# New step lengths for the merge of two pairs of tiles in layers 1 to 3 of a token network

### What does this kernel compute?

```python
h = tokens(patches)
h = h + L0_attn(ln(h)); h = h + L0_experts(ln(h))     # layer 0
h = h + L1_attn(ln(h)); h = h + L1_experts(ln(h))     # wide attention, then a narrow one, top 2 of 8
h = h + L2_attn(ln(h)); h = h + L2_experts(ln(h))     # softmax mixed with a positional softmax, top 4 of 16
h = h + L3_attn(ln(h)); h = h + L3_experts(ln(h))     # decayed linear attention and a gated MLP, top 2 of 8

# layer 2's attention
q, k = split(x @ w_qk.T);  a = softmax(q k^T * scale);  g = sigmoid(gating)
attn = (1 - g) * a + g * pos_score;  attn = attn / attn.sum(-1)
y = (attn @ (x @ w_v.T)) @ w_proj.T + b_proj
```

### What does the change do?

The table of lengths has new values for 20 steps and one step more (`xr`); a step that is not in it counts 1. Nothing else is changed: the same instructions, data and waits are there, and what can differ is the order of the steps on each engine.

```diff
-LENGTH = {"wide_q": 10, "wq_cp": 5, "wide_k": 10, "wk_cp": 6, "wide_v": 10, "wv_cp": 4, "S": 13, "sm_scale": 2,
-          "sm_max": 2, "sm_sub": 2, "sm_exp": 2, "sm_sum": 2, "px": 6, "vb": 5, "pn": 3, "pc": 2, "oc": 2, "oc0": 2, "oc1": 2, "pt": 5, "pc0": 2, "pt2": 3, "pc2": 2,
-          "av": 13, "o_tr": 4, "o_cp": 4, "wide_out": 8, "qkT": 11, "v": 3, "kx": 6, "proj": 3, "lat": 2, "big": 8,
-          "big_cp": 4, "yg": 8, "ff1": 24, "ff_m": 2, "ff2": 7, "mix_a": 3, "mix_b": 3, "m_sum": 3, "r_cos": 4, "P_m": 2}
+LENGTH = {"wide_q": 10, "wq_cp": 5, "wide_k": 10, "wk_cp": 6, "wide_v": 10, "wv_cp": 4, "S": 14, "sm_scale": 4,
+          "sm_max": 4, "sm_sub": 4, "sm_exp": 4, "sm_sum": 4, "px": 6, "vb": 7, "pn": 4, "pc": 4, "oc": 4, "oc0": 4, "oc1": 4, "pt": 5, "pc0": 2, "pt2": 3, "pc2": 2,
+          "av": 8, "o_tr": 4, "o_cp": 4, "wide_out": 8, "qkT": 14, "v": 12, "kx": 11, "proj": 10, "lat": 2, "big": 8,
+          "big_cp": 4, "yg": 8, "ff1": 34, "ff_m": 2, "ff2": 12, "mix_a": 4, "mix_b": 4, "m_sum": 4, "xr": 4, "r_cos": 4, "P_m": 2}
```

### What does the profiler show before the change?

The page is one execution under the profiler, slowest core; times in us unless marked ns, Lnnn a source line. Parts: engine busy times, 40 slices in busy tenths (PEclk is TensorE's granted clock), DMA queues, the critical chain, the costliest instruction groups (busy, mean ns, idle before and its releaser), DMA issues. The chain is left out here.

```text
span 4657.7 us, 60546 instructions
## 1 busy us (share of the span) xinstructions
PE 3320.0 (71%) x19444; PEld 2831.9 (61%) x19444; DVE 2496.0 (54%) x7017; ACT 1549.4 (33%) x3890; POOL 1030.9 (22%) x1308
## 2 busy tenths in 40 slices
PE   5666656654759999998686776658946676666792
PEld 3425344342758888888685555548846666666792
DVE  5464645743664555554454444437854444443683
ACT  3242423422542323332331222215633333333450
POOL 2231322411010211211001333320032232322005
PEclk7666766765887889898787666659976556566896
DMA  5315040000530000000220000005520000000552
GB/s 206 116 40 190 0 156 3 12 9 19 155 108 7 16 11 14 16 7 10 73 74 18 20 20 19 19 24 165 165 72 10 10 18 9 18 10 12 156 180 70
DMA packets 187471, 262.71 MB, mean 56 GB/s; under 512 B 62521, under 2 KB 140407, under 8 KB 187130
## 3 DMA queue, kind: packets, MB, share of 16 engines
q1 hardware_dynamic: 128858, 220.54, 14.8%
q0 software_dynamic: 58368, 39.21, 3.7%
HBM read 140.04 MB, written 118.77 MB: 56 GB/s over the span
## 5 line engine op out<-in xcount | busy, mean ns | idle before, releaser
L1086 PE MATMUL L0ps<-L0t_kv,c_bmask 111*111 111x444 f32 x440 | 309.8, 852 | 168.8 <-POOL L0t_kv L1023 168.6
L1023 POOL TENSOR_TENSOR L0t_kv<-L0t_P,L0t_small 111x444 f32<-111x444 f32 x220 | 244.6, 1132 | 437.1 <-DVE L0t_small L835 437.1
L1086 PEld LDWEIGHTS L0ps<-L0t_kv,c_bmask 111*111 111x111 f32 x440 | 101.3, 258 | 371.8 <-POOL L0t_kv L1023 353.4
L827 DVE TENSOR_TENSOR L0t_kv<-L0t_P,L0t_vb 111x444 f32<-111x444 f32 x220 | 188.1, 864 | 110.4 <-ACT L0t_vb L990 109.1
L987 ACT ACTIVATE L0t_vb<-L0ps 111x444 f32<-111x444 f32 x220 | 118.4, 538 | 232.9 <-PE L0ps L1086 231.4
L3115 PE MATMUL L3ps<-L3t_xT,c_l_w 96*128 96x111 f32 x704 | 152.8, 421 | 4.0 <-ACT L3t_xT L228 4.0
L3115 PEld LDWEIGHTS L3ps<-L3t_xT,c_l_w 96*128 96x128 f32 x704 | 149.9, 330 | 7.5 <-ACT L3t_xT L228 7.5
L2128 POOL DMA_INDIRECT L3t_yk<-y_rows,L3t_ixg x96 | 133.0, 1385 | 34.7 <-issue 34.7
L213 PE MATMUL L3ps<-c_ident,L3t_V 111*96 111x111 f32 x132 | 28.6, 382 | 153.0 <-DVE L3t_V L204 152.8
L990 ACT ACTIVATE L0t_vb<-L0t_vb 111x444 f32<-111x444 f32 x220 | 126.0, 573 | 7.0
L2111 POOL DMA_INDIRECT x_rows<-L2t_x,L2t_ixc x88 | 119.5, 1358 | 33.5 <-issue 32.3
(11 more groups left out here) (749 smaller groups left out, 10581.7 us busy)
## 6 DMA issues: line engine op xcount, KB each, us to landing
x_rows<-zero SPq DMA_DIRECT2D x18, 1920.0 KB
y_rows<-zero SPq DMA_DIRECT2D x18, 1920.0 KB
l3b_raw<-in_l_w SPq DMA_DIRECT2D x52, 576.0 KB
l2b_raw<-in_l_w SPq DMA_DIRECT2D x52, 432.0 KB
l0b_raw<-in_l_w SPq DMA_DIRECT2D x36, 360.0 KB
l2b_rows_in<-x_rows SPq DMA_DIRECT2D x52, 192.0 KB
y_rows<-l2b_rows_out SPq DMA_DIRECT2D x52, 192.0 KB, 2.0
cap_raw<-in_l_w SPq DMA_DIRECT2D x16, 576.0 KB, 7.1
```

Of the source, the lines that this page charges most:

```text
L827: dve.tensor_tensor(B[c]["kv"][:, :, :], B[c]["P"][:, :, :], B[c]["vb"][:, :, :], ALU.mult).then_inc(done[c], 1)
L1023: pool.tensor_tensor(B[c]["kv"][:, :, :], B[c]["P"][:, :, :], over(B[c]["small"][:, 6, :].unsqueeze(2), [T, H, NTOK]), ALU.mult).then_inc( ...
L1086: pe.matmul(ps[c][0:T, 1, 0:H * NTOK], K["bmask"][:, :], B[c]["kv"][:, :, :].rearrange("p h m -> p (h m)"), start=True, stop=True).then_in ...
```

### What were the times without the change?

| | |
|---|---|
| time, median of 3 | 4661.36 us (4652.89 to 4665.12) |
| profiled execution, its time and its span | 4659.6 us, 4657.7 us |
| busy share of the span | PE 71%, DVE 54%, ACT 33%, POOL 22% |
| granted TensorE clock, mean | 0.73 |

### What was expected?

With no instruction added, time was to move only where steps cross on one engine and it then waits. Layers' +20, +38 and +30 us made +88, taken as +79 for slack: 4740 us, range 4690 to 4795 us.

### Did it help?

The edit cost 4.1% of the run time.

| | before | after |
|---|---|---|
| time, median | 4661.36 us | 4850.38 us (4831.05 to 4881.30, 5 runs) |
| ratio | | 1.041, 95% interval 1.038 to 1.044 |
| profiled execution: span, mean granted clock | 4657.7 us, 0.73 | 4879.4 us, 0.70 |

The kernel became slower by 189 us. The profiled execution of after is the longest of the five, 31 us above their median, so its parts are a little longer than typical. Some 16 us of its span lie ahead of layer 1, where no order was changed; they aren't part of the change's cost.

The account below looks back on a forecast made before the run.

Parts of the forecast that it names:

- The crossings: Pairs of steps changing places on one engine, mainly VectorE and ScalarE at the merges' existing waits; time moves only there.
- Layer 1, +20 us: In layer 1's merges, wide_q must follow h1, n2_stats, n1_norm and f0_cp, so starts 2 us later each: +20 us.
- would add: More idle time in TensorE may also lower its granted clock, adding time; no size was given.
- Layer 2, +38 us: In layer 2, vb after f0_cp and xr on ScalarE delays the probabilities' transpose 3.5 to 4.4 us, ten merges: +38 us.
- Layer 3, +30 us: In layer 3, proj ahead of f1_tr and big_cp ahead of r3_sq delay lat and ff1, some 3 us each: +30 us.
- The discount: Over all three layers, slack should absorb some of the +88 us sum, so +79 us was taken.

### Why the prediction had the right sign and less than half the size

The main cause of the 189 us is the granted clock of TensorE in layer 1, which fell from 0.84 to 0.74 in the mean. The new lengths put two steps of one pair of tiles, h1 (the sum behind wide_out) and n2_stats, ahead of the other pair's n1_norm on VectorE, and n2_log and n2_rstd ahead of its f0_cp on ScalarE. TensorE then waits 1.26 and 1.10 us behind wide_out where it waited 0.67 us, and the products behind run at half clock (0.50 instead of 1.00) for some 17 us, and in four of ten merges for longer: wide_q takes 10.39 us instead of 5.61. The layer's token part grew by 127.6 us, and 107.7 of them are longer products. With that crossing alone put into the kernel before, it took 91 us more, of which layer 1's token part had 19 us of idle time and 75 us of longer products. With it alone taken out of the kernel after, the time fell from 4850 to 4747 us. And with the kernel after's order kept but useless products put into the two waits, it fell to 4759 us, though some 12 us of that come from the start of the layer, where the kernel before had a low clock too.

Point by point:

- The crossings. The prediction worked them out from the step lengths (the diff has 22 new values, not 20), and the orders on the engines have them: n1_norm, f0_cp, vb, big_cp and proj. It left out two on ScalarE in layer 1, the copy f4_cp ahead of the copy pc0, and g_exp ahead of pc2. They cost a wait of 0.7 us a merge; with the rest of layer 1's order as before they made some 8 us.
- Layer 1, +20 us, 2 us a merge by the later start of wide_q. The idle time grew by 19.9 us, as forecast. But that was a sixth of the layer's loss: its products took 107.7 us longer. This is the step that failed. The prediction named a lower clock as something that "would add" and put nothing into the sum for it; its range ended at 4795 us. The wait was priced as if the work behind it ran as before.
- Layer 2, +38 us, since the value copy vb now runs only behind f0_cp and xr and holds up the probabilities' transpose. The mechanism was right: that crossing put alone into the kernel before cost 52 us in all and 53.8 us in the layer. The transpose waited 4.1 us more a merge (3.5 to 4.4 forecast). The sum was made up differently: 17 us came back, since the wait ahead of the output product vanished, and 7 us at the first transpose, and 37 us came on top by longer products. The layer's granted clock was 0.61 there against 0.66 before; that the added idle time lowered it wasn't tried in this layer.
- Layer 3, +30 us, 3 us a merge by lat and ff1 starting later. It grew by 24.8 us in the kernel after and by 26.8 us with the old table in layer 1 alone. The nearness of these numbers to 30 is luck. The table load and r3_log now behind big_cp are in the timeline, and the transpose f3_tr ahead of ff1 waits 3.92 us for them; but it had waited 2.0 to 3.8 us before, so it lost only 0.7 us a merge, and all the layer's idle time grew by 9.9 us, a third of the forecast. The other 14.9 us are longer products. That a lower clock made them is likely but wasn't tried; the mean clock is 0.60 in both, to the two digits shown.
- The discount. The sum of 88 us was cut to 79 us for slack. Layer 1 had none: TensorE is busy for over nine tenths of the time there in 100 us windows, and the forecast idle time came in full. Layers 2 and 3 had more than the 9 us taken off: 31 us of idle time came for the 68 forecast.

The waits in the sum, 88 us, stand against 51 us of idle time that TensorE gained in the three layers, and the longer products, which the sum lacked, made 152 us.

Both kernels had lost the higher level once already in this merge, behind the router's small products and the waits between them: before, the clock fell at about 1735 us and was at 0.50 until 1752 us, in the middle of wide_out; after, it rose at about 1831 us. So TensorE has just been given its higher level when the waits come. Before, TensorE was busy for 3.81 and 3.51 us of the next two stretches of 4 us and kept the level; after, for 2.78 and 2.86 us, and lost it. The single wait of 0.67 us isn't always harmless: in the kernel before and in the one with the crossing taken back, one merge of ten lost the level behind it, while in two other executions with that order none did. The Trainium skill, in "TensorE: Matmul & The Clock Gate", section "A second HAM failure mode: psum-queue depth-cycling", tells of a kernel in which TensorE "micro-idles" between groups of products often enough that its clock goes to and fro between two levels. The trace agrees that short waits are enough: neither of the two was longer than 1.3 us.

The shares of the crossings of layer 1 don't add up simply. The one behind wide_out alone made 94 us in the layer, the others (f4_cp and g_exp) 8 us, all together 128 us. With the first alone wide_k ran at the low level in one merge of ten, with all in four. A merge with a slow wide_k took about 89 us from one wide_q to the next, one without 80 to 82 us, so three more of them are most of the 26 us left over. Whether the other crossings make those long stretches, or whether their number differs between executions (the one profiled with all was 31 us above its kernel's median), stays open.

### What carries over to other kernels?

Price a new wait in a dense stretch of TensorE twice: its own length, and the products behind it at half clock for as long as the level stays low. Here 2 us of wait brought about 9 us of loss (94 us in ten merges), so in a stretch at a clock near 1.00 it is worth asking first whether the change puts idle time there, and an order that looks better balanced by lengths of steps may be worse for one crossing. An order made by comparing fractions is brittle: two of the four steps that moved ahead behind wide_out did so on exact ties (n2_stats against n1_norm, 18/174 and 12/116; n2_rstd against f0_cp, 21/174 and 14/116).

### What did the runs show of the hardware?

- Useless work can shorten a kernel: 13 products of 111x192 in each merge, 4.65 us of them, took 109 us off a part of 969 us, and the granted clock of that part rose from 0.74 to 0.86. Some 12 to 16 us of the 109 lie at the part's start, ahead of the merges.
- Two waits of 1.26 and 1.10 us, with 0.69 us of transposes between them, were followed by the loss of TensorE's higher level for some 17 us or more of dense products, in all ten merges (the first wait was 1.37 us at most). Behind a single wait of 0.67 us at the same place the level fell in one merge of ten in the kernel before.
